# Cross attention: the low value product one tile behind the high ones, and SyncE's transfers of the eighth pair in another order

## The edit

In the cross attention the product of `p_lo` of tile t is no longer issued right after the two products with `p_hi` of tile t, but after those of tile t + 1. `pv_done` of a tile moves with it. At the 13th tile the order is: product with `p_hi`, low product of the 12th tile, closing product. In the eighth pair SyncE issues the second group of `d_rows` earlier, and the third group behind the copy for the 13th tile.

```diff
                     if new:
                         d_rows(pr.b + 1, 0)
+                        d_rows(pr.b + 1, 1)
                     if spread:
                         spread_rest(after)
...
                         load_context(sp, pr.b + 1)
-                    if new:
-                        d_rows(pr.b + 1, 1)
                     if after and pr.g == 0:
                         row(after)
-                    if new:
-                        d_rows(pr.b + 1, 2)
                     k = st.slot(pr.hp, CT - 1)
                     sp.wait_ge(s["exp_done"], (pr.g + 1) * CT)
                     sp.dma_start(p_lo[sh.CLAST:sh.CLAST + LEFT, k, :].bitcast(F32),
                                  p_hi[TWICE:sh.CLAST, k, :].bitcast(F32)).then_inc(s["prow_in"], 16)
                     if new:
+                        d_rows(pr.b + 1, 2)
                         d_rows(pr.b + 1, 3)
...
+                def low_values(pr, t):
+                    kp, k, kr = pr.bs % 2, st.slot(pr.hp, t), st.krows[t]
+                    pe.wait_ge(s["plo_done"], pr.g * CT + t + 1)
+                    mm(u_ps[0:st.drows, :], cn_hi[0:kr, kp, t, 0:DC + 1], p_lo[0:kr, k, :], start=False,
+                       stop=False).then_inc(s["pv_done"], 1)
+
                 def values(pr, t):
...
                         mm(dst, cn_hi[:, kp, t, 0:DC + 1], p_hi[:, k, :], start=False, stop=False)
+                        low_values(pr, t - 1)
                         pe.wait_ge(s["plo_done"], (pr.g + 1) * CT)
                         pe.wait_ge(s["prow_in"], 16 * (pr.g + 1))
...
                     mm(dst, vh, p_hi[0:kr, k, :], start=t == 0, stop=False)
                     mm(dst, vl, p_hi[0:kr, k, :], start=False, stop=False)
+                    if st is CROSS:
+                        if t:
+                            low_values(pr, t - 1)
+                        return
                     pe.wait_ge(s["plo_done"], pr.g * st.nt + t + 1)
                     mm(dst, vh, p_lo[0:kr, k, :], start=False, stop=t == st.nt - 1).then_inc(s["pv_done"], 1)
```

## The program it belongs to

```python
h = _layernorm(x, g2, b2)
q = (h @ wq2).reshape(B, Sq, 16, 64)
k = (cond @ wk2).reshape(B, Sk, 16, 64)      # cond: (8, 1601, 96)
v = (cond @ wv2).reshape(B, Sk, 16, 64)
attn = softmax(einsum('bqhd,bkhd->bhqk', q, k) * 64 ** -0.5)
x = einsum('bhqk,bkhd->bqhd', attn, v).reshape(B, Sq, 1024) @ wo2 + bo2 + x
```

## Baseline

| | |
|---|---|
| measured | 1773.67 us |
| profiled execution | 1774.35 us, span 1772.4 us |
| busy: TensorE / VectorE / ScalarE | 1742.3 / 1496.6 / 1497.6 us |
| share of the last chain on TensorE / VectorE / DMA | 84% / 7% / 3% |
| L922 and L923, the two exponentials, x960 each | 612 and 620 ns |
| L1225, `p_lo`, x960 | 717 ns |
| L1700, L1701, L1703, value products | 408, 394, 395 ns |

### Profiler output for the unedited kernel

The page is one execution under the profiler, slowest core; times in us unless marked ns, Lnnn a source line. Parts: engine busy times, 40 slices in busy tenths (PEclk is TensorE's granted clock), DMA queues, the critical chain, the costliest instruction groups (busy, mean ns, idle before and its releaser), DMA issues.

```text
span 1772.4 us, 32568 instructions
## 1 busy us (share of the span) xinstructions
PE 1742.3 (98%) x10560; PEld 1504.9 (85%) x10560; DVE 1496.6 (84%) x3007; ACT 1497.6 (84%) x3250; POOL 435.4 (25%) x487
## 2 busy tenths in 40 slices
PE   8999999999999999999999999999999999999999
PEld 7888888878888888888888888888888888888877
DVE  5777777778898989889989889998999899889974
ACT  3688888868898999889988988998999899988893
POOL 0343333321230224023202311241223022301101
PEclk9999999999999999999999999999999999999999
DMA  4100020032335223533443353235323532352320
GB/s 121 13 2 1 3 41 2 2 91 44 55 56 125 52 52 63 117 54 57 89 93 58 55 109 68 52 57 111 77 52 55 128 55 52 53 110 52 55 48 25
DMA packets 147175, 106.46 MB, mean 60 GB/s; under 512 B 102144, under 2 KB 115328, under 8 KB 147008
## 3 DMA queue, kind: packets, MB, share of 16 engines
q1 hardware_dynamic: 146592, 104.24, 30.6%
q10 hardware_dynamic: 416, 0.13, 0.0%
HBM read 11.08 MB, written 1.05 MB: 7 GB/s over the span
## 4 chain that ended last, share of the span: by engine, by line
PE 84%; DVE 7%; DMA 3%; ACT 2%; SPq 2%; issue 1%; ACTq 0%; DVEq 0%
PE bank L1674 19%; PE bank L1700 10%; PE bank L1703 10%; PE bank L1701 10%; PE bank L1636 9%; PE bank L1592 6%; DVE mxp L1206 3%; DVE p_lo L1225 2%; PE bank L1425 2%; PE bank L1615 2%; PE bank L1613 2%; PE bank L1614 2%; PE bank L1632 2%; PE bank L1653 2%; PE bank L1654 2%; PE bank L1655 2%
## 5 line engine op out<-in xcount | busy, mean ns | idle before, releaser
L1225 DVE TENSOR_TENSOR p_lo<-p,p_hi 128x512 fp32r<-128x512 f32 (+1 forms) x960 | 687.4, 717 | 20.4 <-ACT p_hi L923 19.7
L1206 DVE TENSOR_REDUCE mxp<-bank 128x1 f32<-128x400 f32 (+1 forms) x1024 | 558.2, 566 | 67.7 <-PE bank L1636 60.3
L922 ACT ACTIVATE p<-bank 128x512 f32<-128x512 f32 x960 | 587.4, 612 | 17.4 <-PE bank L1674 12.6
L923 ACT ACTIVATE p_hi<-bank 128x512 fp32r<-128x512 f32 x960 | 595.4, 620 | 0.0
L1636 PE MATMUL bank<-ct_hi,q_hi 96*128 96x400 f32 (+1 forms) x1024 | 325.7, 357 | 3.8 <-DVE mxp L1206 2.6
L781 POOL TENSOR_TENSOR o_sum<-o_sb,o_sum 128x256 f32<-128x256 f32 x112 | 89.3, 797 | 934.2 <-ACT o_sb L889 934.2
L1700 PE MATMUL bank<-p_hi,cn_hi 128*97 128x512 f32 x768 | 313.2, 408 | 0.4 <-ACT u_sb L832 0.4
L1703 PE MATMUL bank<-p_lo,cn_hi 128*97 128x512 f32 x768 | 303.4, 395 | 0.2 <-DVE p_lo L1225 0.2
L1701 PE MATMUL bank<-p_hi,cn_lo 128*97 128x512 f32 x768 | 302.5, 394 | 0.0
L1674 PE MATMUL bank<-q_hi,a_both 128*128 128x256 f32 x832 | 234.5, 282 | 3.3 <-DMA x_new<-wt 3.1
L1674 PE MATMUL bank<-q_lo,a_both 128*128 128x256 f32 x832 | 234.5, 282 | 0.0
(11 more groups left out here) (157 smaller groups left out, 2854.4 us busy)
## 6 DMA issues: line engine op xcount, KB each, us to landing
x_new<-wt SPq DMA_DIRECT2D x128, 112.0 KB, 2.3
a_both<-wt SPq DMA_DIRECT2D x128, 112.0 KB, 2.2
x_new<-wt SPq DMA_DIRECT2D x128, 96.0 KB, 2.1
a_both<-wt SPq DMA_DIRECT2D x128, 96.0 KB, 2.1
zn_hi<-zn_hi SPq DMA_DIRECT2D x31, 224.0 KB, 3.9
zn_lo<-zn_lo SPq DMA_DIRECT2D x31, 224.0 KB, 3.9
x_new<-raw SPq DMA_DIRECT2D x16, 384.0 KB, 4.9
a_both<-raw SPq DMA_DIRECT2D x16, 384.0 KB, 4.9
```

The source lines that it names most:

```text
L922: nc.scalar.activation(p_32[0:kr, k, :], s_ps[bank][0:kr, :], ACT.Exp, scale=SCALE)
L923: nc.scalar.activation(p_hi[0:kr, k, :], s_ps[bank][0:kr, :], ACT.Exp, scale=SCALE).then_inc(s["exp_done"], 1)
L1206: v.tensor_reduce(mxp[:, k, n // 4, n % 4:n % 4 + 1], mx[n % len(mx)][:, 0:MXW[n % 4]], AX.X, ALU.max).then_inc(s["mx_read"], 1)
L1225: v.tensor_tensor(out=p_lo[0:kr, k, :], in0=p_32[0:kr, k, :], in1=p_hi[0:kr, k, :].bitcast(F32), op=ALU.subtract).then_inc(s["plo_done"], 1)
```

## Forecast, written ahead of the run

The prediction took TensorE to bound the cross attention (1304.4 of 1320 us) and summed 1773.7 - 10 (waits before the closing product) + 1 (later exponentials) = 1764.7 us. It predicted 1764.5 us, range 1757 to 1775.

## Timing with the edit

The kernel now needs 2.3% more time.

The changed kernel takes 1810.99 us (median of four, 1806.95 to 1814.84), the kernel before beside it 1773.29 us. The ratio is 1.0229, 95% interval 1.021 to 1.0249: about 38 us slower. The profiled execution has a span of 1805.0 us.

What follows compares the result with a forecast made beforehand.

Steps and rivals of the forecast that it cites:

- 1 us of loss: Cross attention exponentials start about 1 us later after their scores; ScalarE, 89% busy, should mostly absorb it, costing 1 us.
- The way to the other side that the forecast gave: Late exponentials let ScalarE's bursts reach TensorE: 0.25 us lost in each of 64 pairs, about 1780 us; slower overall 0.15.
- The forecast's 10 us of gain: At batch boundaries, issuing the copy into p_lo earlier removes about 10 of 11.3 us of waits before the closing product.
- The later low product was to change little in TensorE's own order: Between boundaries TensorE's products already follow without gaps; the later low product hides only 0.2 us at the 13th tile.
- The argument that the moved groups are wanted only seven tiles into the next pair: At batch boundaries, the copy can go ahead of the third group of differences, whose successors are wanted seven tiles later.

## Looking back

### Why the prediction was wrong

The forecast was 1764.5 us, faster; the change is 2.29% slower, 1810.99 us.

**The main cause.** The product that closes a tile's use of its slot was moved behind the high products of the next tile, and with it the signal that lets the exponential four tiles on start. In the kernel before, exponentials waited for their scores, 12.6 us in all, and for no value product; in the changed kernel the waits for the late value product come to 115.6 us in 222 places. Some 73 us of ScalarE's idle time stand before one exponential of each pair, that of tile 5: it is released by the low product of tile 1, which now comes behind the eight output products that TensorE makes for the pair before. The stricter wait alone, put into the kernel before with no product moved, took 1794.57 us beside 1771.76, ratio 1.0138. The change without that wait took 1788.24 us, ratio 1.0098, for 1.0229. Both put the slot wait at about 23 of the 38 us.

**ScalarE, 89% busy, was to absorb most of the later start, and 1 us of loss was put into the sum.** This step failed. The lateness was named and nearly sized (about 1 us; ScalarE's gap before the exponential of tile 5 is 1.16 us), but its price was guessed from an average. ScalarE's 11% of spare time lay elsewhere. Most exponentials started 0.6 to 1.5 us after their scores, held by ScalarE's own queue, but those of tiles 5 to 7 started 0.04 to 0.17 us after them (medians over 64 pairs), and there the later release struck: tile 5 started 1.87 us after its scores for 0.09. By tile 12, the last of the pair, ScalarE was still late by half a microsecond (1.34 for 0.86). VectorE's subtractions waited 41.0 us for `p_hi` where they had waited 15.4, and TensorE's idle time in the cross attention rose from 15.6 to 30.8 us. The way to the other side that the forecast gave, exponentials so late that ScalarE's bursts reach TensorE, is near what happened, with two corrections: the burst that made the long gap is TensorE's own, the eight output products (1.06 us), and the price is not the same in each pair. The slot wait alone cost 14 us over the 2nd to 7th pairs of seven batches, 0.3 us a pair, and 10 us in the eighth and first pairs, 0.7 us each. Taken out of the change it gave back 6 us in the former, where TensorE then still waits for `q_hi`, and 11 in the latter. The forecast's 10 us of gain was not there at all.

**The later low product was to change little in TensorE's own order, since between boundaries its products already follow each other without gaps.** Gapless meant that nothing was to be won, not that nothing was to be lost. In the kernel before, the low product of tile 0 filled just the time until ScalarE had written `q_hi`; the first maxima product came 0.1 us after it. With it deferred TensorE waited there in 60 pairs, 15.3 us in all for 0.5. With the low product of tile 0 alone put back the changed kernel took 1799.13 us, ratio 1.0157 for 1.0229; without the slot wait as well it took 1778.75 us, 1.0039.

**Of the 11.3 us that TensorE waited before the closing products, about 10 us were to be won by SyncE's new order.** This step failed too. 3.5 of the 11.3 us were waits for VectorE and not for the copy, but they went too, 1.0 us is left. The time was not won. With SyncE's new order alone the kernel took 1771.83 us beside 1771.76, ratio 0.9994 (0.9983 to 1.0005). The wait moved to the `kap` rows, the rows that a pair's first scores need: TensorE waited 12.6 us for them at the boundaries, for 0.3 before. 5.2 us of it stand in the eighth pairs, because the group of differences that was moved forward now goes out ahead of them; this is why the eighth pairs gained only 6.5 us. 7.4 us stand in the pairs behind, which lost 6.8: two large groups now follow the copy, and SyncE starts the next pair's chain 3.0 us behind the closing product where it was 0.9. The argument that the moved groups are wanted only seven tiles into the next pair looked at their own readers and not at the `kap` rows queued behind them.

**Together the parts cost more than their sum.** The deferral alone is at 1.0166 and SyncE's order alone at 0.9994, but both at 1.0229, 0.7 points more. By place, with the deferral in, SyncE's order gains nothing in the eighth pairs (159.1 and 159.0 us over seven batches) and loses 8.2 us in the pairs behind them (149.1 to 157.3). Over the cross attention scores wait 17.4 us for `kap` rows, 15.0 of them in these two pairs, for 3.2 us in all with the deferral alone. By the traces the slot wait is the link: with all of TensorE's waits before a pair's first scores counted, whatever released them, the two pairs have 18.1 us in the changed kernel and 12.6 us once the slot wait is out, just what SyncE's order has alone. By which transfer or copy the later start of ScalarE reaches these rows no run takes apart.

**What stays open.** With the slot wait gone and tile 0 back, the kernel is still 0.39% slower (0.23 to 0.55%), 8 us. By place, against SyncE's order alone, 4.6 us of it are in the second and third pairs and 3.9 in the eighth; its cause was not isolated. The costs overlap, so the parts named here do not add up to the 38 us exactly.

### What to carry to other kernels

When a product or a read is moved later, write down which buffer it releases and who waits for that buffer: a delayed consumer shortens the ring by as much, and a semaphore that stands for three buffers at once delays the writers of all three. Read the producer's timeline, not its busy share, and find the pieces that start the moment their inputs are there: here three exponentials of thirteen had under 0.2 us to spare, the others more. Look also at what stands between two releases on the engine that gives them. And when a transfer is moved ahead of others in a queue, follow the others to their readers through the next stage, since a wait removed in one pair can stand again in the next.

The Trainium skill, Perfetto Trace Analysis, section Optimization Strategy, says that the same gap repeating on the engine that should be saturated can mean that there is not enough room for the next tile to be allocated, through the number of buffers or the tile sizes. Here the repeated gap, 1.16 us, stood on ScalarE and not on the saturated TensorE, and it came with the same four slots as before: the longer time that a slot was held made it.

### What the runs showed of the hardware

SyncE's issue of two transfers normally occupied it for 1.2 us (877.30, 1.23 us), but for 3.27 us at 873.99, when five large transfers (two groups of differences and `spread_rest`) had been issued in the 5 us before. It was so at all seven boundaries of the kernel with SyncE's order alone: from the first to the last of the four `kap` issues there passed 3.8 to 4.2 us, in the kernel before 1.9 to 2.8. The likely reading is that an issue behind much unfinished traffic holds up the issuing engine itself, and with it all that it has to issue next; what holds it was not measured by itself.

At the same seven places the score product that waited for these rows started 0.35 to 0.36 us after the last of them had landed.
